# A linear-attention stage rebuilt: chunks of 128 tokens with a carried state, scores in four row quadrants, batches interleaved in two halves

### What does this kernel compute?

```
# first attention, x after a layer norm, xx = (x shifted by one token) - x
r, k, v = (x + xx*maa_r) @ Wr.T, (x + xx*maa_k) @ Wk.T, (x + xx*maa_v) @ Wv.T
g = silu((x + xx*maa_g) @ Wg.T)
w = exp(-exp(time_decay)); u = time_faaaa               # one number per head
w_mat[i, j] = w**(i-j-1) if i > j, u if i == j, else 0  # inside a chunk of Q tokens
att = r @ k * w_mat
y = att @ v + r @ state * w**i                          # i: token in the chunk
state = w**Q * state + (k * w**(Q-1-j)) @ v
out = (group_norm(y) * gamma + beta) * g @ Wo.T         # x = x + out

# cross-attention, q = layer_norm(x), kv = the context; f(x) = x + 1 if x > 0 else exp(x)
gate = sigmoid(q @ Wg.T + bg)
k, v = split(kv @ Wkv.T)
a = (f(q @ Wq.T) @ (f(k).T @ v)) / (f(q @ Wq.T) . sum(f(k)) + 1e-6)   # per head
out = (a * gate) @ Wo.T                                 # x = x + out
```

### What was edited?

All of `attention_and_context` is written anew; the later stages are as they were. Per batch the tokens are two chunks of 128, and the first chunk leaves a state that is added to the second. The scores of a block (one half of the channels, one chunk) are four matmuls, one for each 32 rows of the array, each with four heads' masked receptance side by side as 512 columns into a bank of its own. The receptance is masked by four copies per batch instead of 32. The denominators of the cross-attention have the tokens on partitions (16 columns per 128 tokens). The loop over batches is unrolled to five rounds: round i does the front half (projections, scores, context) of batch i and the back half (group norm to output) of batch i-1. The back half has one bank, the context one, its sums one, y one, the scores four. The context is now loaded into two buffers in turn.

```diff
-    SC = SEQ + P
-    RING = 3
-    ATTS = 8
+    quad = psum("a_quad", QUADS)                 # QUADS = 4 banks
+    y_bank, chain_bank, ctx_bank, sum_bank = (psum("a_" + n) for n in (...))
+    ctxT = [scratch[...], sb("a_ctxT", [P, KT, CTX])]
# TensorE: scores
-        pe.matmul(b[:, 0:SEQ], k_sb[:, half, 0:P], r, start=True, stop=True)
-        pe.matmul(b[:, SEQ:SC], k_sb[:, half, P:SEQ], r[:, P:SEQ], start=True, stop=True).then_inc(score_psum.sem, 1)
+    def scores(i, n):
+        half, t = n // TOK, n % TOK
...
+            pe.wait_ge(*att_ready(i, 2 * n))
+        for q in range(QUADS):
+            quadrant = slice(32 * q, 32 * q + 32)
+            last = pe.matmul(q_bank(q), k_sb[quadrant, half, t * P:(t + 1) * P],
+                             r_head[quadrant, half, t].rearrange("p m s -> p (m s)"), start=True, stop=True)
+    def add_block(i, n):
...
+        if t == 1:
+            pe.matmul(y_bank[:, tokens], state[:, half, :], r_on[:, half, :], start=True, stop=False)
+        pe.wait_ge(*att_ready(i, 2 * n + 2))
+        for m in range(MASKS):
+            for q in range(QUADS):
+                last = pe.matmul(y_bank[32 * q:32 * q + 32, tokens], v_pad[:, t, half * 4 + q, 32 * m:32 * m + 32],
+                                 att[:, s, q * 4 + m, :], start=(t == 0 and m == 0), stop=(m == MASKS - 1))
# TensorE: a context tile waits for the reading of the tile ahead of it
+    def context(i, p):
...
+            if n >= 1:
+                pe.wait_ge(v_ones_ready.sem, n)
+                pe.wait_ge(k_feat_ready.sem, n)
...
+            last = pe.matmul(ctx_bank[0:m, :], ctxT[i % 2][:, k, p * P:p * P + m], w["XWkvT"][:, k, :],
# TensorE: the order of a round
+    for i in range(BATCH + 1):
+        j, front, back = i - 1, i < BATCH, i >= 1
+        if front: norm_transposed(i)
+        if back: y_transposed(j)
+        if front: context(i, 0); project(i); project_left(i); context(i, 1); project_gate(i)
+        if back: z_transposed(j)
+        if front: context(i, 2); state_sum(i)
+        if back: attention_out(j)
+        if front: scores(i, 0); context(i, 3)
+        if back: second_transposed(j)
+        if front: context(i, 4); scores(i, 1); add_block(i, 0); context(i, 5)
+        if back: query(j)
+        if front: scores(i, 2); add_block(i, 1); context(i, 6)
+        if back: denominators(j)
+        if front: scores(i, 3); add_block(i, 2)
+        if back: context_gate(j)
+        if front: context(i, 7); add_block(i, 3); context(i, 8)
+        if back: attend(j)
+        if front: context(i, 9)
+        if back: attended_transposed(j)
+        if front: context(i, 10)
+        if back: context_out(j)
+        if front: context(i, 11); context(i, 12); context(i, 13)
# ScalarE: negative part, values, exponential of a tile; VectorE: k_feat alone
+    step(act.activation(k_neg[0:m, s, :], ctx_bank[0:m, 0:DIM], ACT.Relu, scale=-1.0))
+    act.copy(v_ones[0:m, s, :, 0:P], ctx_bank[0:m, DIM:]...)
+    act.activation(k_exp[0:m, s, :], k_neg[0:m, s, :], ACT.Exp, scale=-1.0)
# VectorE: decay of a block, two of 1024 columns
-        dve.tensor_tensor(att[:, n_ % ATTS, :], bank[(1, 2, 7)[n_ % RING]][:, 0:SC], decay[:, half * 16 + h, :], ALU.mult)
+        for pair in range(2):
+            dve.tensor_tensor(att[:, s, 8 * pair:8 * (pair + 1), :], quad[:, pair * 1024:(pair + 1) * 1024]...,
+                              decay[:, half * 16 + 8 * pair:half * 16 + 8 * (pair + 1), :], ALU.mult)
```

More of the change, by code:

```diff
@@ L81, in attention_and_context, with stages, psum @@
[L81 to L85, removed]
+        def stages(name, n):
+            sem = ctx.enter_context(nc.semaphore(name))
+            return [Signal(sem, n, k) for k in range(n)]
+        def psum(name, banks=1):
+            return ctx.enter_context(nc.psum_tensor(name, [P, banks * 512], F32))
@@ L141, in attention_and_context @@
[L141 to L159, removed]
+        g_mean, g_var, g_rstd, g_square = (sb(n, [P, TOK * HEADS]) for n in ("g_mean", "g_var", "g_rstd", "g_square"))
@@ L251, in chain, with load @@
-                def chain(i, more):
-                    def at(*points):
-                        for p in points:
-                            if p >= MID:
-                                point(i, p)
-                            elif more:
-                                point(i + 1, p)
-                    act.wait_ge(*lnT_psum(i, 1))
-                    act.copy(lnT[:, :, 1:], bank[0][:].rearrange("p (a b) -> p a b", a=KT)).then_inc(lnT_ready.sem, 1)
+                def load(name):
+                    act.dma_start(w[name][:], d[name].rearrange("(k p) n -> p k n", p=P)).then_inc(
+                        (kv_weights_in if name == "XWkvT" else weights_in).sem, 16)
@@ new lines, in _, with step @@
+                for name in ("WkT", "WrT", "WvT", "WgT", "XWkvT"):
+                    load(name)
+                act.dma_start(ctxT[0][:, :, :], d["ctxT"][0].rearrange("(k p) s -> p k s", p=P)).then_inc(ctx_in[0].sem, 16)
+                for name in ("WoT", "XWqT", "XWgT", "XWoT"):
+                    load(name)
+                steps = [0]
+                def step(ins):
+                    steps[0] += 1
+                    ins.then_inc(act_step.sem, 1)
+                    act.wait_ge(act_step.sem, steps[0])
@@ L293, in chain @@
-                    act.wait_ge(*gate_psum(i, 1))
-                    for k in range(KT):
-                        last = act.activation(gate[:, k, :], bank[2][:, k * SEQ:(k + 1) * SEQ], ACT.Tanh,
-                                              bias=hbg[:, k:k + 1], scale=0.5)
-                    last.then_inc(gate_tanh.sem, 1)
-                    at(1, 2, 3, 4)
-                passes(act, ahead, chain)
+                                        q_bank(2)[:, j * DIM:(j + 1) * DIM].rearrange("p (q m e) -> p q m e", q=8, m=4))
@@ new lines, in _, with decay_part @@
+                last.then_inc(tables_ready.sem, 1)
+                act.wait_ge(zeroed.sem, 6)
+                act.wait_ge(const_in.sem, 16 * len(consts_list))
+                def decay_part(e):
+                    act.wait_ge(decay_arg.sem, e + 1)
+                    act.activation(decay[:, e * 16:(e + 1) * 16, :], decay[:, e * 16:(e + 1) * 16, :], ACT.Exp).then_inc(decay_exp.sem, 1)
+                for i in range(BATCH + 1):
+                    j, front, back = i - 1, i < BATCH, i >= 1
+                    if front:
+                        transposed_norm(i)
+                    if back:
+                        square(j)
+                    if front:
+                        context(i, 0)
+                        keep_projections(i)
+                    if i == 0:
+                        decay_part(0)
+                    if front:
+                        context(i, 1)
+                        gate_tanh(i)
+                    if i == 0:
+                        decay_part(1)
+                    if back:
+                        keep_zT(j)
+                    if front:
+                        context(i, 2)
+                        context(i, 3)
+                        context(i, 4)
+                    if back:
+                        keep_ln2T(j)
+                    if front:
+                        context(i, 5)
+                    if back:
+                        query_exp(j)
+                    if front:
+                        context(i, 6)
+                    if back:
+                        context_gate(j)
+                    if front:
+                        context(i, 7)
+                        keep_y(i)
+                        context(i, 8)
+                        context(i, 9)
+                    if back:
+                        keep_aT(j)
+                    if front:
+                        for p in range(10, CTILES):
+                            context(i, p)
@@ L341, in ahead, with step, norm_stats @@
-                def ahead():
-                    for e in range(4):
-                        decay_part(e)
-                        point(0, e)
-                    point(0, 4)
-                    dve.wait_ge(tri_copied.sem, 4)
+                steps = [0]
+                def step(ins):
+                    steps[0] += 1
+                    ins.then_inc(dve_step.sem, 1)
+                    dve.wait_ge(dve_step.sem, steps[0])
+                def norm_stats(src, k):
+                    for t in range(TOK):
+                        last = dve.bn_stats(stats[:, k, t, :], src[:, t, :])
+                    return last
@@ new lines, in norm_sums, with normalize @@
+                def norm_sums(k):
+                    for t in range(TOK):
+                        last = dve.bn_aggr(mean_var[:, k, t, :], stats[:, k, t, :])
+                    last.then_inc(stats_ready[k].sem, 1)
+                def normalize(dst, src, i, k):
+                    dve.wait_ge(*rstd_ready[k](i, 1))
+                    for t in range(TOK):
```

(301 more changed lines are left out.)

589 lines of the change are left out of this document (260 added, 329 removed).

### Where does the old version spend its time?

How to read it: one execution, slowest core, us unless ns; L and a number is a source line. 1 busy time by engine, 2 the same in 40 slices (tenths; PEclk the granted TensorE clock), 3 DMA queues, 4 the chain that set the end, 5 groups by cost and what they waited for, 6 DMA issues and landing times. The chain is left out here.

```text
span 1528.0 us, 21970 instructions
## 1 busy us (share of the span) xinstructions
PE 1248.0 (82%) x7408; PEld 826.1 (54%) x7408; DVE 888.0 (58%) x1912; ACT 623.3 (41%) x1207; POOL 241.1 (16%) x232
## 2 busy tenths in 40 slices
PE   3786877977967899999957497988699877998886
PEld 1554654744736788888745143535355443653355
DVE  3454454454555677777744476677566574666622
ACT  4321321412413455565522054554354345544540
POOL 0000000000004355544333001200120002100000
PEclk8898997998986999999968589999999899999998
DMA  7001010010003111111013412332232213331100
GB/s 248 1 2 43 0 43 0 0 43 0 1 0 105 42 42 42 42 42 35 25 58 93 110 33 52 88 63 69 45 92 42 70 33 81 76 83 39 34 8 7
DMA packets 63349, 73.90 MB, mean 48 GB/s; under 512 B 12089, under 2 KB 49913, under 8 KB 63249
## 3 DMA queue, kind: packets, MB, share of 16 engines
q1 hardware_dynamic: 60528, 68.36, 17.5%
q10 hardware_dynamic: 2720, 4.26, 0.8%
HBM read 59.96 MB, written 12.46 MB: 47 GB/s over the span
## 5 line engine op out<-in xcount | busy, mean ns | idle before, releaser
L1685 DVE TENSOR_REDUCE chunk_max<-c_bank 128x1 f32<-128x512 f32 (+1 forms) x512 | 264.2, 566 | 148.9 <-PE c_bank L1921 147.1
L1515 ACT ACTIVATE probs<-c_bank 128x512 f32<-128x512 f32 x384 | 224.4, 599 | 301.2 <-PE c_bank L1945 298.7
L1921 PE MATMUL c_bank<-k_stack,q_stack 96*128 96x512 bf16 (+1 forms) x512 | 172.3, 364 | 40.7 <-DVE chunk_max L1685 21.1
L1945 PE MATMUL c_bank<-q_stack,k_stack 99*128 99x256 bf16 (+1 forms) x832 | 159.6, 282 | 39.4 <-DMA q_stack<-max_row 24.4
L1945 PEld LDWEIGHTS c_bank<-q_stack,k_stack 99*128 99x128 bf16 (+1 forms) x832 | 73.8, 102 | 125.7 <-issue 43.5
L1959 PE MATMUL c_bank<-probs,c_v 128*32 128x256 f32 (+1 forms) x1664 | 120.4, 406 | 3.2 <-ACT c_den L1504 1.8
L534 PE MATMUL a_bank<-a_XWkvT,lut_all 128*128 128x512 f32 (+1 forms) x208 | 110.7, 660 | 10.4 <-DMA lut_all<-in_ctxT 10.3
L1921 PEld LDWEIGHTS c_bank<-k_stack,q_stack 96*128 96x128 bf16 x512 | 51.3, 101 | 114.2 <-DVE chunk_max L1685 74.5
L723 PE MATMUL b_bank<-lnT_hi,w_hi 128*128 128x512 f32 x256 | 104.9, 410 | 7.4 <-DVE h_full L957 6.7
L724 PE MATMUL b_bank<-lnT_lo,w_hi 128*128 128x512 f32 x256 | 102.8, 402 | 0.0
L725 PE MATMUL b_bank<-lnT_hi,w_lo 128*128 128x512 f32 x256 | 102.7, 401 | 0.0
(11 more groups left out here) (261 smaller groups left out, 2314.9 us busy)
## 6 DMA issues: line engine op xcount, KB each, us to landing
k_stack<-k_parts SPq DMA_DIRECT2D x96, 128.0 KB, 4.3
k_parts<-k_part SPq DMA_DIRECT2D x24, 384.0 KB, 3.0
c_ctxT<-in_ctxT SPq DMA_DIRECT2D x5, 1601.0 KB, 7.0
k_stack<-k_parts SPq DMA_DIRECT2D x96, 72.1 KB, 2.7
lut_all<-in_ctxT SPq DMA_DIRECT2D x3, 1601.0 KB, 6.6
landing<-in_gateT SPq DMA_DIRECT2D x8, 512.0 KB, 3.9
landing<-in_upT SPq DMA_DIRECT2D x8, 512.0 KB, 4.8
landing<-in_downT SPq DMA_DIRECT2D x8, 512.0 KB, 5.8
```

Of the source, the lines that this page charges most:

```text
L1515: act.activation(probs[:, (g * PAIRS + b) % 2, t % 4].rearrange("p t s -> p (t s)"), score_bank(g, t)[:], ACT.Exp).then_inc(prob_ready.sem, 1)
L1685: dve.tensor_reduce(chunk_max[:, u % (2 * GROUP), c:c + 1], bank[MAX_BANKS[n % 3]][:, 0:width(c)], AX.X, ALU.max).then_inc(max_read.sem, 1)
L1921: pe.matmul(bank[MAX_BANKS[n % 3]][:, 0:width(c)], q_stack[0:STACK, g * GROUP + h, j * P:(j + 1) * P], k_stack[0:STACK, g % 2, h, c * CHUN ...
L1945: last = pe.matmul(score_bank(g, t)[0:m, e * SEQ:(e + 1) * SEQ], k_stack[0:DEEP, g % 2, h, tile * P:tile * P + m], q_stack[0:DEEP, g * GRO ...
```

### How long did it take before?

| what | value |
|---|---|
| median of 3 runs | 1527.29 us (1523.53 to 1530.59) |
| profiled execution, its own time | 1529.78 us |
| its span in the profile | 1528.0 us |
| granted TensorE clock, mean | 0.907 of full |
| TensorE busy (PE) | 1248.0 us, 82% |
| VectorE busy (DVE) | 888.0 us, 58% |
| ScalarE busy (ACT) | 623.3 us, 41% |
| GpSimd busy (POOL) | 241.1 us, 16% |

### What did the forecast say?

TensorE was taken to bound the rewritten stage, busy for 332 of 417 us. 30 + 4 x 74 + 40 = 366 us, 96 us under 462, gives 1431 us; predicted 1432 us, between 1395 and 1480.

### Faster or slower?

New time over old: 0.920, so faster.

The kernel took 1405.53 us (median of 4 executions, 1404.26 to 1412.86) against 1528.94 us of the kernel before beside it: a ratio of 0.920, with a 95% interval of 0.915 to 0.925. The profiled execution took 1404.26 us, its span is 1402.5 us. The stage that was rewritten now ends at 338.2 us in the profile instead of 462.6 us, which is 124 us, all of the gain.

The account below looks back on a forecast made before the run.

Parts of the forecast that it names:

- the value matmuls' column groups: Value matmuls already run in four column groups, 16 in 0.86 us; if row groups overlap alike, scores cost some 6 us a batch.
- 30 us to the start: The first front half can start near 30 us instead of 47.6, since no context tiles go ahead of it.
- the lone back half: The last batch's back half, after the four rounds, stands alone with no front to overlap, at an estimated 40 us.
- I estimate 74 us a round: Front of one batch with back of another: 57 us of TensorE work a batch, other work only partly filling the context's gaps.
- The fall in the scores' cost: TensorE's scores, 128 us or 32 a batch, fall to some 6 a batch, taking 104 of 332 busy us.
- The context's single bank: A context tile runs matmul, ScalarE, VectorE, then the next matmul: an estimated 4 us a tile, 52 us for 13.
- The way to the other side: Row quadrants one after another and fixed-order stalls make a round 104 us, about 1550 us in all; slower was given 0.04.
- stalls of the fixed order: The engine programs' fixed order turns the one-bank chains into stalls, costing another 15 us a round.

### Why was the prediction right, and where its sum was off?

The forecast was 1432 us, 96 us less; measured were 1405.5 us, 123 us less than before. The direction and the reasons held; the gain was a quarter larger.

The gain has two main causes: the scores take 66 us less of TensorE's time, and the back half of a batch (group norm to output) now lies inside the front half of the next, so that TensorE hardly waits. The second is what the rewritten kernel depends on most: with the same instructions put in series it took 1509.1 us, 104 us more, only 1.5% under the kernel before. In series a front and a back half took 102.3 us, in one round of the two together 67.2 us, of which TensorE waited for 6.4. A part of this wasn't in the forecast: alone, the back half runs at a granted clock of 0.55, and TensorE idles for 18.7 of its 44.1 us; inside a full round the clock is 1.00, and its 25.4 us of matmuls add only 11.5. The Trainium skill's "TensorE: Matmul & The Clock Gate", in "What's actually happening", says that recent activity sets the gate; these clocks agree.

These 104 us are counted from the rewritten kernel in series, in which nothing fills the back half's waits. In the kernel before, tiles of the context (L534) filled part of them, so that against it less was to be had:

```profile
125.34 1.11 PE L499 MATMUL a_bank<-ident,a_lnx 128*128 128x128 f32 x4 [3.22 <-DVE a_lnx L389]
126.47 3.00 PE L534 MATMUL a_bank<-a_XWkvT,lut_all 128*128 128x512 f32 x4
129.31 1.89 PE L506 MATMUL a_bank<-a_ln2T,a_XWqT 128*128 128x256 f32 x8
```

Up to the stage's end TensorE's idle time fell by 35 us (114 to 79). The larger part of the 124 us is busy time, which fell by 90 us (349 to 259), 66 of them in the scores. From 0 to the stage's end, before and after:

```profile
0.00:462.60 462.60, 348.76 (x1792) 239.81 (x1792) 225.90 (x518) 128.90 (x318) 9.75 (x25) 0.89 0.09 31
0.00:338.20 338.20, 258.86 (x1520) 162.52 (x1520) 155.22 (x330) 98.78 (x234) 36.12 (x38) 0.93 0.12 43
```

Counted from the kernel before, then, the cheaper scores are the largest single part, and the overlap keeps the rewritten kernel from losing them again to waits.

Part of the scores' fall is due to the four row groups (32 rows of the array each, with a matmul of its own). The forecast took it from the value matmuls' column groups that row groups would overlap alike. They do: a block of four score matmuls took 1.07 us from start to start, and 3.5 us when each read all 128 rows; that kernel took 1436.3 us, 31 us more. The Trainium skill's "TensorE: Matmul & The Clock Gate", in "Measured speedup vs the span model", gives 3.07 for four row tiles of 512 columns; this case shows 3.5 / 1.07 = 3.3.

The sum of the forecast was 30 us to the start, four rounds of 74 us and 40 us for the lone back half. Start and end were near (23.8 and 44.1 us), and the first round took 68.8 us. The step that failed is "I estimate 74 us a round": that was 57 us of busy time and 17 of waits; in a full round 67.2 us were measured, 60.8 and 6.4. Two terms were wrong, in opposite directions.

- The fall in the scores' cost was set at 104 us, from 128 us of busy time. That was the sum of two groups of rows that overlap. By starts, a head of the kernel before took 0.65 us; its timeline:

```profile
72.78 0.59 PE L587 MATMUL a_bank<-r_head,k_sb 128*128 128x256 f32 x2
73.21 0.38 PE L588 MATMUL a_bank<-r_head,k_sb 128*128 128x128 f32 x2
73.43 0.60 PE L587 MATMUL a_bank<-r_head,k_sb 128*128 128x256 f32 x2
```

  32 heads are 20.8 us a batch, 83 us in all. After, four blocks are 4.3 us a batch, 17 us in all; 66 us went, not 104. With 66 the forecast's busy time would have been 66.5 us a round. That only 60.8 were measured goes with the clock, which the forecast had left out: its mean was 0.89 from 46 to 463 us in the kernel before, and 1.00 in a full round. So it is in part luck that 57 us came so near; how much of the 5.7 us is clock wasn't measured apart.

- The context's single bank was feared too much. A tile does cost 3.7 us where nothing stands between two tiles, with 1.28 us of waiting, against the 4 us estimated; in the kernel after:

```profile
80.96 1.96 PE L649 MATMUL a_ctx_bank<-a_XWkvT,lut_all 128*128 128x512 f32 x4 [1.28 <-DVE k_feat L418]
84.66 1.96 PE L649 MATMUL a_ctx_bank<-a_XWkvT,lut_all 128*128 128x512 f32 x4 [1.28 <-DVE k_feat L418]
```

  But in most of a round projections, scores and the back half stand between two tiles and cover the wait. In three rounds all waits for the context's tiles came to 12.8 us, 4.3 a round.

The way to the other side was row groups one after another and stalls of the fixed order, 15 us a round each. The stalls didn't come: TensorE idled for 6.4 us in a round. Without overlapping row groups a round grew by 9.1 us when all rows were read, and by 13 to 18 us when one group of 32 rows was used for all.

What stays open: undone one at a time, the overlap and the row groups come to 104 + 31 = 135 us, more than the whole 123 us of the gain, so the rest of the rewriting together has no gain in this count, which doesn't show that each of its parts has none. The chunks of 128 tokens (which take a third off the columns of the scores), the masks and the denominators weren't tried alone, nor was the start, 24 us earlier. With the scores on one row group and the halves in series the kernel took 1569.3 us, 40 us above the kernel before, so the remaining parts alone didn't make it faster in that form; that form also lacks the context work that filled the back half's waits before.

### What carries over to other kernels?

When a serial chain of small steps leaves the matmul engine idle, put the chain of one batch inside the dense part of the next: against the same work in series it gave back 21 us of waits a round here, and another 14 us of busy time as the clock stayed up. Compare also with what already filled those waits before. Size a matmul group from start to start, not by adding the busy times of groups that overlap. A single buffer between engines costs little where other work stands between its uses; count the places where none does.

### What did the runs show of the hardware that was not expected?

With all score matmuls on one group of 32 rows, the granted clock fell though TensorE hadn't paused in the block ahead. A block of eight 512-column matmul instructions on these rows ran for 3.6 us. Behind three of the four blocks of the second round the clock was 0.57, 0.54 and 0.57; behind the other, just as long, it stayed at 1.00. The stretches behind the four blocks (from:to, length, busy us and instructions of each engine, clock, DMA share, GB/s):

```profile
129.60:132.70 3.10, 3.10 (x6) 1.27 (x6) 2.36 (x2) 0.00 (x0) 0.00 (x0) 0.57 0.00 0
...
141.60:146.70 5.10, 5.10 (x49) 3.46 (x48) 2.78 (x3) 1.07 (x3) 0.00 (x0) 1.00 0.01 3
150.30:152.80 2.50, 2.50 (x36) 1.77 (x35) 2.36 (x3) 0.00 (x0) 0.00 (x0) 0.54 0.00 0
...
160.10:165.00 4.90, 4.90 (x40) 3.00 (x40) 2.35 (x2) 0.00 (x0) 0.00 (x0) 0.57 0.01 3
```

Blocks as long on all 128 rows left it at 1.00 through three full rounds. What sets one block apart from the other stays open. By difference, the lower clock cost about 19 us of the 60 by which the stage grew with one row group.

In the first round of the kernel after, VectorE stood behind GpSimd. VectorE adds the diagonal of the decay in 16 operations of 128x128; the median of one is 342 ns, the longest took 3770 ns. By line (durations min/median/max), and VectorE's timeline:

```profile
L545 DVE SCALAR_TENSOR_TENSOR decay<-diag,faaaa,decay x32: 337/342/3770, 41.9 to 58.2; 128x128 f32<-128x128 f32 x32
```

```profile
41.87 9.72 DVE L545 SCALAR_TENSOR_TENSOR decay<-diag,faaaa,decay 128x128 f32<-128x128 f32 x16
...
54.22 4.28 DVE L545 SCALAR_TENSOR_TENSOR decay<-diag,faaaa,decay 128x128 f32<-128x128 f32 x16
```

GpSimd worked on 128x2048 and 128x512 tiles until 48.0 us; from 41.87 to 48 us VectorE got three operations through. TensorE then waited 9.5 us for the context's tile. The Trainium skill's "SBUF — State Buffer", in "SBUF: two separate sides", says that a VectorE instruction with two SBUF inputs and a GpSimd one that reads SBUF exclude each other for a whole instruction; this trace agrees, with one VectorE operation to each of three GpSimd operations. No run took this wait away.
